# Two-input VectorE work with one operand in PSUM, and edge attributes as stationary operands

**Profiler page.** How to read it: one execution, slowest core, us unless ns; L and a number is a source line. 1 busy time by engine, 2 the same in 40 slices (tenths; PEclk the granted TensorE clock), 3 DMA queues, 4 the chain that set the end, 5 groups by cost and what they waited for, 6 DMA issues and landing times. The chain is left out here.

```text
span 8248.8 us, 151370 instructions
## 1 busy us (share of the span) xinstructions
PE 3636.9 (44%) x47504; PEld 2808.1 (34%) x47504; DVE 5612.6 (68%) x9207; ACT 1185.4 (14%) x1356; POOL 5532.2 (67%) x5224
## 2 busy tenths in 40 slices
PE   2586787766466000387755661000133333333331
PEld 0255566666456000265554560000122222222221
DVE  2256899999789998199999899962224444444442
ACT  0010000000000776000000005752101111111110
POOL 0005777778887770578877877777357777777776
PEclk9999996677788555558999985555555555555555
DMA  2113445588688996146665888964122222222221
GB/s 94 47 48 75 125 126 187 190 277 288 221 294 259 320 326 234 29 137 196 219 187 163 275 279 284 324 232 129 59 55 78 78 78 78 78 78 78 78 78 54
DMA packets 640649, 1327.74 MB, mean 161 GB/s; under 512 B 183990, under 2 KB 288988, under 8 KB 640570
## 3 DMA queue, kind: packets, MB, share of 16 engines
q1 hardware_dynamic: 343226, 912.58, 32.5%
q0 software_dynamic: 174048, 205.59, 10.7%
q10 hardware_dynamic: 123296, 208.71, 7.1%
HBM read 823.79 MB, written 502.55 MB: 161 GB/s over the span
## 5 line engine op out<-in xcount | busy, mean ns | idle before, releaser
L623 POOL DMA_INDIRECT got<-table,src_i x3232 | 3653.2, 1130 | 985.4 <-issue 985.4
L1577 POOL DMA_INDIRECT e_got<-b_table,e_index x1616 | 1549.6, 959 | 499.7 <-issue 420.3
L1614 DVE TENSOR_TENSOR e_pre<-e_a,e_got 128x256 f32<-128x256 f32 x404 | 179.3, 444 | 1122.3 <-DMA e_got<-b_table,e_index 1102.9
L1660 PE MATMUL e_tp<-ident,e_pre 128*128 128x128 f32 x808 | 277.3, 447 | 1167.2 <-DVE e_pre L1614 1167.2
L1368 DVE TENSOR_TENSOR_SCAN s_run<-s_same,msg 128x1552 f32<-128x1552 bf16 x202 | 684.1, 3387 | 15.9 <-ACT s_same L1325 8.9
L1059 PE MATMUL fp<-pp,x_t 128*128 128x98 bf16 x9696 | 540.4, 222 | 337.9 <-DVE x_t L1016 170.4
L1332 ACT ACTIVATE acc<-s_run 128x1552 f32<-128x1552 f32 x202 | 602.2, 2981 | 562.7 <-DVE s_run L1368 295.5
L1225 PE MATMUL segps<-ident,last 128*97 128x128 f32 x2 | 1.0, 498 | 1461.3 <-PEq L136 1461.3
L1059 PEld LDWEIGHTS fp<-pp,x_t 128*128 128x128 bf16 x9696 | 508.9, 107 | 369.4 <-issue 192.3
L547 POOL DMA_INDIRECT a_starts<-xn,start_i x98 | 95.6, 975 | 757.0 <-DVE xn L591 728.3
L1669 PE MATMUL e_mp<-w_sb,e_hid 64*128 64x64 f32 x3232 | 452.2, 430 | 222.5 <-ACT e_hid L1686 114.6
(11 more groups left out here) (263 smaller groups left out, 7617.5 us busy)
## 6 DMA issues: line engine op xcount, KB each, us to landing
rows<-acc SPq DMA_DIRECT2D x202, 776.0 KB
s_back<-flow SPq DMA_DIRECT2D x202, 528.0 KB
u_lo<-edge_hots SPq DMA_DIRECT2D x202, 512.0 KB, 4.6
x_ti<-lane_hots SPq DMA_DIRECT2D x202, 512.0 KB
flow<-got ACTq DMA_DIRECT2D x138, 528.0 KB, 3.6
got<-table,src_i POOLq DMA_INDIRECT x3232
row_starts<-zero ACTq DMA_DIRECT2D x202, 256.0 KB
edge_hots<-g_lo SPq DMA_DIRECT2D x101, 512.0 KB
```

The costliest lines, as they stand in the source:

```text
L623: pool.indirect_dma_start(got[:, r, t], None, table, bass.IndirectOffsetOnAxis(ap=src_i[:, b * BT + t:b * BT + t + 1], axis=0)).then_inc(g ...
L1577: pool.indirect_dma_start(got[:, u, t], None, b_table, bass.IndirectOffsetOnAxis(ap=index[:, u, t:t + 1], axis=0)).then_inc(gathered[u], 16)
```

**Old kernel.**

| what | us |
|---|---|
| median of three runs | 8,225.61 |
| profiled execution, its own time | 8,250.72 |
| profiled execution, span | 8,248.8 |
| VectorE busy | 5,612.6 (68%) |
| GpSimd busy | 5,532.2 (67%) |
| TensorE matmul busy | 3,636.9 (44%) |
| setup | 0 to about 670 |
| layer 1's gathers; its messages | 725 to 3,075; 2,690 to 3,270 |
| layer 2's gathers; its messages | 3,475 to 5,850; 5,020 to 5,850 |
| VectorE busy in 2,800 to 2,900, in 5,500 to 5,600 | 95.80, 23.73 |
| counting loop of the setup, period of two batches | 5.65 |
| layer 1's and early layer 2's messages, period of a batch | 5.76 |

**Computes.**

```python
def _kgconv(x, src, dst, e, W, b, ai_w, ai_b, aj_w, aj_b, ew_w, ew_b):
    x = x @ W.T + b
    alpha = x[dst] @ ai_w.T + ai_b + (x[src] @ aj_w.T + aj_b) + (e @ ew_w.T + ew_b)
    alpha = jax.nn.leaky_relu(alpha, 0.01)
    m = jax.ops.segment_max(alpha, src, num_segments=N_NODES)
    ex = jnp.exp(alpha - m[src])
    s = jax.ops.segment_sum(ex, src, num_segments=N_NODES)
    alpha = ex / (s[src] + 1e-16)
    return jax.nn.relu(jax.ops.segment_sum(alpha * (x[src] + e), dst, num_segments=N_NODES))

e = r @ rel_w.T + rel_b                      # r: edge attributes [206250, 32]
h = relu(layernorm(x)); x = x + two layers of _kgconv(h)
h = relu(layernorm(x))                       # max layer
t = relu(concat(h[dst], h[src] - h[dst]) @ W1 + b1) @ W2 + b2
x = x + segment_max(t, dst)
```

**Patch.** The attribute products take the attributes as the stationary operand, 128 edges at a time, with 8 moving columns, all ahead of the counting loop; the results are in the layout that is wanted, and go from PSUM to the tiles `z` without a detour through memory. In the stages of a layer the numbers that one-hots are compared with (except in the two-value look-ups), the doubled values that one-hots are multiplied with, and the weights that messages are multiplied with are copied to PSUM by VectorE, the last two in portions of 32 batches, and read from there.

```diff
-            attr_in = sb("attr_in", [P, RING, SPAN], F32, c)
-            terms = sb("terms", [2 * QUARTERS, RING, SPAN], F32, c)
-            terms_p = [pb(f"terms_p{j}", [P, SPAN], F32, c) for j in range(2)]
-            v_ready, terms_ready, terms_copied, terms_back = (sem(f"t_{n}") for n in ("v", "re", "co", "ba"))
+            attr_in = sb("attr_in", [P, RING, SLAB * P], F32, c)
+            terms_p = [pb(f"terms_p{j}", [P, RING * SLAB, 2 * QUARTERS], F32, c) for j in range(2)]
+            v_ready, terms_ready, terms_copied = (sem(f"t_{n}") for n in ("v", "re", "co"))
             attr_loaded = [sem(f"t_lo{r}") for r in range(RING)]
-            terms_out = [sem(f"t_ou{r}") for r in range(RING)]
...
-                    def load(b, r):
-                        act.dma_start(attr_in[:, r], attr_t[:, bass.ds(b * SPAN, SPAN)]).then_inc(attr_loaded[r], 16)
-
-                    def copy(b, r, turn):
-                        act.wait_ge(terms_ready, b + 1)
-                        act.wait_ge(terms_out[r], 16 * turn)
-                        act.activation(terms[:, r], terms_p[r % 2][0:2 * QUARTERS, :], ACT.Copy).then_inc(terms_copied, 1)
-                        act.wait_ge(terms_copied, b + 3)
-                        act.dma_start(term_rows[:, bass.ds(b * SPAN, SPAN)], terms[:, r]).then_inc(terms_out[r], 16)
-
-                    for b in range(RING + 1):
-                        if b:
-                            copy(b - 1, b - 1, 1)
-                        load(b, b % RING)
-                    with act.Fori(0, TURNS - 1) as i:
-                        for u in range(1, RING + 1):
-                            copy(i * RING + (u + RING - 1), (u - 1) % RING, i + 2)
-                            load(i * RING + (u + RING), u % RING)
-                    for b in range(NBATCH - 1, NBATCH):
-                        copy(b, b % RING, b // RING + 1)
+                    def load(c):
+                        m = slice(c * SLAB * P, min((c + 1) * SLAB, QW) * P)
+                        act.dma_start(attr_in[:, c % RING, 0:m.stop - m.start], attr_t[:, m]).then_inc(attr_loaded[c % RING], 16)
+
+                    for c in range(min(RING, SLABS)):
+                        load(c)
+                    for c in range(SLABS):
+                        act.wait_ge(terms_ready, c + 1)
+                        if c + RING < SLABS:
+                            load(c + RING)
+                        if c % RING == RING - 1 or c == SLABS - 1:
+                            g = c // RING
+                            low, high = g * RING * SLAB, min((c + 1) * SLAB, QW)
+                            for k in range(2):
+                                act.activation(z[k][:, :].rearrange("p (q m) -> p q m", q=QUARTERS)[:, :, low:high],
+                                               terms_p[g % 2][:, 0:high - low, k * QUARTERS:(k + 1) * QUARTERS].rearrange("p m q -> p q m"),
+                                               ACT.Copy).then_inc(terms_copied, 1)
...
-                    def attr_terms(b, r, turn):
-                        pe.wait_ge(attr_loaded[r], 16 * turn)
-                        pe.wait_ge(terms_copied, b + 1)
-                        pe.matmul(terms_p[r % 2][0:2 * QUARTERS, :], v_q[:, :, :].rearrange("p k q -> p (k q)"),
-                                  attr_in[:, r], start=True, stop=True).then_inc(terms_ready, 1)
+                    def attr_terms(c):
+                        g = c // RING
+                        pe.wait_ge(attr_loaded[c % RING], 16 * (g + 1))
+                        if g > 1 and c % RING == 0:
+                            pe.wait_ge(terms_copied, 2 * (g - 1))
+                        for m in range(c * SLAB, min((c + 1) * SLAB, QW)):
+                            last = pe.matmul(terms_p[g % 2][:, m - g * RING * SLAB],
+                                             attr_in[:, c % RING, (m - c * SLAB) * P:(m - c * SLAB + 1) * P],
+                                             v_q[:, :, :].rearrange("p k q -> p (k q)"), start=True, stop=True)
+                        last.then_inc(terms_ready, 1)
...
-                    over_batches(pe, attr_terms, 0, FIRST_TURNS)
+                    for c in range(SLABS):
+                        attr_terms(c)
                     add_batch(0, 0, start=True)
                     with pe.Fori(0, TURNS // 2) as i:
                         for u in range(1, 2 * RING + 1):
                             add_batch(i * (2 * RING) + u, u % RING)
-                            if u % 2 == 0:
-                                attr_terms((i + FIRST_TURNS) * RING + u // 2, u // 2 % RING, i + (FIRST_TURNS + u // 2 // RING + 1))
...
-        def onehot_rows(dve, out, pairs, b, width):
+        def onehot_rows(dve, out, pairs, b, width, numbers):
 
             half = width // 2
             return dve.tensor_tensor(out.rearrange("p t (n a) -> p t n a", a=2),
-                                     iota_b[:, 0:width].rearrange("p (n a) -> p n a", a=2).unsqueeze(1).to_broadcast([P, BT, half, 2]),
+                                     numbers[:, 0:width].rearrange("p (n a) -> p n a", a=2).unsqueeze(1).to_broadcast([P, BT, half, 2]),
                                      pairs[:, bass.ds(b * BT, BT), :].unsqueeze(2).to_broadcast([P, BT, half, 2]), ALU.is_equal)
...
+        def as_words(ap):
+
+            return ap.bitcast(F32)
+
+        def spread_some(dve, spread, words, pairs, begin, end, filled, nth):
+
+            dve.tensor_copy(words[:, 0:(end - begin) * 3 * BT], as_words(pairs[:, begin * BT:end * BT].rearrange("p t k a -> p (t k a)"))).then_inc(filled, 1)
+            dve.wait_ge(filled, nth)
+
+        def value_columns(dve, out, hot_blk, spread, b, since):
 
             half = NBE // 2
             return dve.tensor_tensor(out.rearrange("p t k (n a) -> p t k n a", a=2),
                                      hot_blk.rearrange("p t (n a) -> p t n a", a=2).unsqueeze(2).to_broadcast([P, BT, 3, half, 2]),
-                                     pairs[:, bass.ds(b * BT, BT)].unsqueeze(3).to_broadcast([P, BT, 3, half, 2]), ALU.mult)
+                                     spread[:, bass.ds(b * BT - since * BT, BT)].unsqueeze(3).to_broadcast([P, BT, 3, half, 2]), ALU.mult)
...
+                number_words = pb(f"g_io{tag}", [P, P // 2], F32, c)
+                numbers = number_words[:, :].bitcast(BF16)
+                words = pb(f"g_sp{tag}", [P, 2 * RING * RING * 3 * BT], F32, c)
+                spread = words[:, :].bitcast(BF16).rearrange("p (t k a) -> p t k a", k=3, a=2)
+                filled = sem(f"g_fi{tag}")
...
-                    onehots(0, 0, 1)
-                    with dve.Fori(0, NBATCH // RING) as i:
-                        for u in range(1, RING + 1):
-                            onehots(i * RING + u, u % RING, i + (u // RING + 1))
-                            maxima(i * RING + (u - 1))
+                    spread_some(dve, spread, words, parts, 0, 1, filled, 2)
+                    onehots(0, 0, 1, 0)
+                    for nth, low in enumerate(range(0, TURNS, 2 * RING)):
+                        high = min(low + 2 * RING, TURNS)
+                        dve.wait_ge(val_ready, 2 * (low * RING + 1))
+                        spread_some(dve, spread, words, parts, low * RING + 1, high * RING + 1, filled, nth + 3)
+                        with dve.Fori(low, high) as i:
+                            for u in range(1, RING + 1):
+                                onehots(i * RING + u, u % RING, i + (u // RING + 1), low * RING + 1)
+                                maxima(i * RING + (u - 1))
...
+                number_words = None if count == 2 else pb(f"x_io{tag}", [P, P // 2], F32, c)
+                numbers = iota_b if count == 2 else number_words[:, :].bitcast(BF16)
...
-                    over_batches(dve, weighed)
+                        value_columns(dve, hot_val[:, k], hot_blk[k][:, :, :], spread, b, since).then_inc(val_ready, 1)
+
+                    spread_some(dve, spread, words, parts, 0, 1, filled, 2)
+                    weighed(0, 0, 0)
+                    for nth, low in enumerate(range(0, TURNS, 2 * RING)):
+                        high = min(low + 2 * RING, TURNS)
+                        dve.wait_ge(val_ready, low * RING + 1)
+                        spread_some(dve, spread, words, parts, low * RING + 1, high * RING + 1, filled, nth + 3)
+                        with dve.Fori(low, high) as i:
+                            for u in range(1, RING + 1):
+                                weighed(i * RING + u, u % RING, low * RING + 1)
...
+                share = pb(f"s_share{tag}", [P, 2 * RING * RING * BT], F32, c)
...
-                        w = weight[:, bass.ds(b * BT, BT)]
+                        w = share[:, bass.ds(b * BT - since * BT, BT)]
...
-                    over_batches(dve, batch)
+                    def shares(begin, end, nth):
```

(81 more changed lines are left out.)

**Outcome.** The edit saved 5.4% of the run time.

The kernel after took 7,779.17 us (median of four runs, 7,775.78 to 7,781.01), the kernel before 8,226.47 us beside it. The ratio is 0.9455, with a 95% interval of 0.9439 to 0.9471: 447 us less. The forecast was 8,105 us, in 8,010 to 8,210.

The account below looks back on a forecast made before the run. VectorE carries both layers' edge stages, with GpSimd's gathers held by its two-SBUF-input instructions; layer 2's messages wait for gathers. 8,226 - 190 (gathers) + 30 (copies) + 60 (setup) = 8,126, stated as 8,105 us, range 8,010 to 8,210.

Parts of the forecast that it names:

- the price of the setup: Setup: 95 us less in the loop, 12 us less readback, about 420 us of passes replacing roughly 250: +60 us, wide.
- the readback: Setup: about 12 us of readback goes away.
- the hope of shorter passes: Setup: the 3,232 short passes may run nearer to 0.11 us than 0.15, so 8,105 us instead of 8,126.
- The loop's share: Setup's loop: 48 of 101 attribute products leave it, some 95 us less.
- layer 2: Layer 2's last 832 gathers, after the 784 possible before the Exp, take 1,060 us instead of about 1,250: 190 us less.
- VectorE's lengths: Value columns, most one-hots and message products: their own lengths should stay with one input in PSUM.
- The rival: VectorE's bf16 work drops to one element a cycle with a PSUM input: about 8,900 us; slower given 0.16.
- the copies and layer 1: Refilling PSUM copies add about 30 us (sixteen of 1.75, eight of 0.7); layer 1's message stage is VectorE's own.

**Why the prediction was wrong.**

**The main cause.** The change made the kernel 447 us faster by two gains that add. With the new setup alone it took 7,999.7 us against 8,229.8 (230 us less). Before, TensorE had stood 209 us ahead of the counting loop and 34 us in it, waiting for attribute loads that were issued one batch ahead; in the new setup it was busy 171.9 of the 172 us of the attribute products. With the PSUM operands alone the kernel took 8,016.0 us (214 us less), because the one-hots and products that now have one input in PSUM no longer hold up GpSimd's gathers. The mean gather fell from 1,130 to 995 ns, and the messages, which had waited 241.8 us, nearly all of it for the last gathers of layer 2, waited 24.0 in the kernel after. That it is a path to SBUF which such an instruction holds is my reading; the runs show that the place of the operand decides.

**The step that failed: the price of the setup.** I forecast 60 us more for it, as the sum of 95 us less in the counting loop, 12 us less for the readback, and 3,232 short passes of 0.11 to 0.15 us (420 us) in place of roughly 250 us. It was 228 us less. This error of 288 us is most of the 347 us between the sum of my terms, 8,126 us, and the measured time; that I then said 8,105 rested only on the hope of shorter passes.
- The passes were 808. One stationary tile of 128 partitions holds 128 edges of all four quarters, so 404 products of two passes cover 206,848 edges; I had counted a product for each of the 1,616 columns. The passes in the kernel after (op, count, ns min/median/max, first and last start):

```profile
L446 PE MATMUL terms_p<-v_q,attr_in x808: 361/361/380, 41.1 to 213.3; 128*128 128x8 f32 x162
```

- A pass took 172.2 us / 808 = 0.213 us, more than my 0.11 to 0.15. Both together: 172 us and not 420. These 248 us are the largest part of the error.
- What they replaced was 308 us, not 250, for which I had given no working. The product's own two passes were 1.87 us a batch, 99 us for the 53 batches ahead of the loop; the other 209 us were waits, about 4 us a batch, for a load issued one batch ahead. The old setup with its loads issued four ahead made the kernel 254 us faster by itself.
- The loop's share was right (103 us against 95). The readback's was not there: from the end of the count to the first gather it was 105 us before and 104 after. And the attribute products began 10.5 us later, for which I had no term.

**Right in its mechanism, somewhat small: layer 2.** I forecast 190 us less for the gathers: at most 784 of the 1,616 can come before ScalarE's Exp, "nearly that many" did already, and the other 832 would go from about 1,250 us to 1,060, at 1.27 us each. In the kernel after just 784 came before the Exp, with one stop of 36.8 us, and the 832 took 1,070 us. The kernel before was at 731, though, and its other 885 took 1,292 us. So this stretch shrank by 222 us, and layer 2 by 206, copies included, where I had about 175.

**Right: VectorE's lengths.** The rival, one element a cycle as soon as an input is in PSUM, did not come: 1,393 and 1,404 ns for 2,400 bf16 elements, against 1,401 and 1,409.

**Mis-sized: the copies and layer 1.** I put the copies to PSUM at 30 us in all. VectorE was busy 28.5 us longer, but the stages with copies in them grew by 22 us in layer 2 and 18 in layer 1. I had layer 1 pay its half with nothing in return. Its peaks and sums stages did grow, but VectorE's 39.7 us wait for the Exp, which ScalarE does only when 65 batches are gathered and stored, shrank to 1.7, and layer 1 came out 17 us shorter. That wait hung on the gathers as much as layer 2's messages did; I had looked at the message stage alone.

**What to carry to other kernels.**

When GpSimd issues indirect DMAs beside VectorE, look at the longest of its issues and at what VectorE runs under them: an operand moved to PSUM can free GpSimd without making VectorE's own instruction longer (only the copies to PSUM are paid for), and the gain is what waits for GpSimd, wherever that is. Before pricing a stage by its period, divide the period into work and wait: a ring of four buffers is no prefetch if the load is issued behind the consumer of the batch before. And count the passes of a rewritten product from its tile's shape, not from the old loop's.

**What the runs showed of the hardware.**

- **A held gather can lock two engines into step.** With both inputs of the 1.41 us product in SBUF, each gather in layer 2's sums took 1.80 us and about one was issued per batch of 2.11 us (103 in 213 us), also when the 0.57 us one-hot beside it had an operand in PSUM; with both changed, it was 0.94 us and one in 1.24 us. With only the one-hots' numbers back in SBUF the kernel was 27 us slower, with only the doubled values of the long products 144. The Trainium skill, page "SBUF — State Buffer", section "Who interferes with whom", has it that an instruction with two SBUF inputs contends with a GpSimd instruction that reads SBUF, and that one with at most one SBUF input does not, unless it runs in a mode that uses both of VectorE's ports. The traces agree with both halves (1.80 and 0.94 us). The same section reports a probe in which `tensor_tensor` did not stall a DMA from GpSimd; for these indirect ones the measurement says otherwise.
- **What stayed held.** In layer 1's first look-ups some 100 gathers took 1.86 us in both kernels. They fall on an instruction with one tensor and a scalar as inputs (128x2048 bf16, median 0.74 us before and 0.84 after) and on the one-hot behind it, which the change left with both inputs in SBUF. The 0.92 us more than a free gather's 0.94 are longer than this one-hot lasts (0.56 us before, 0.66 after), so it is not all the one-hot's; how much the first instruction holds by itself, no run separates.
- **bf16 kept its rate with one input in PSUM**: 1,404 ns for 2,400 elements and 569 for 800 in the sums stages, 0.52 ns for each element between, as with both in SBUF (1,409 and 568). The fp32 products with one input in PSUM took 1,224 ns for 1,040 elements and 686 for 512, 1.02 ns each. So the bf16 ones ran two elements in the time of one fp32 element. The Trainium skill, page "VectorE: DVE Perf Modes", section "The perf-mode tier table (the rule you actually need)", gives one element a cycle for such an instruction with any operand in PSUM. The measurement differs, and it decides.
- **A granted clock of 1.00 in the profile can stand where the lower level rules.** In the old setup with its loads issued four batches ahead, 88 of the 96 passes recorded ahead of the counting loop took 0.59 to 0.63 us. The other eight took 0.88 to 1.06 us, and all lie in two stretches of 3.4 us, from 82.8 and 93.1 us, in which the granted clock was 0.50. In that kernel's counting loop it was 0.51 (the 1.2 GHz level for nearly all of it), the two passes of a product took 1.87 us together, and a counting matmul came every 0.10 us. The kernels before and after show 1.00 (2.4 GHz) there, but 1.87 us for the same two passes (before) and 0.10 us from one counting matmul to the next (both). Their traces hold no clock record ahead of 1,271 and 1,038 us. I conclude from the lengths that they ran these loops at the lower level too. So nothing was lost there when loads came early: the loop took 250 us against 288, for the waits that were gone. Why TensorE ran at the faster level ahead of the loop in that kernel alone, and what made it fall, is open.
- **Recorded VectorE lengths can grow without costing time.** The look-ups' product of layer 1 had a median of 1,059 ns in the kernel after and 964 before, and the stage was 467 us long in both.
